# Two engines on the turned banks, output banks of their own in the last turns, and row loads ahead of row stores

### What is the reference?

```python
def step(S, inp):                       # S is 32x32 for each head
    qt, kt, vt, at, gft = inp
    S1 = S + at[..., :, None] * einsum('bhk,bhkv->bhv', kt, S)[..., None, :]
    S2 = jnp.exp(gft)[..., None] * S1
    S3 = S2 + at[..., :, None] * einsum('bhk,bhkv->bhv', kt, S2)[..., None, :] + kt[..., :, None] * vt[..., None, :]
    o = einsum('bhk,bhkv->bhv', qt, S3)
    return (S3, o)
_, o = jax.lax.scan(step, S0, ...)      # over 8192 rows
out3 = jnp.stack([z, z, o], axis=2).reshape(B, 3 * N, H, HD)
out = out3[:, -N:]
```

### Which lines change?

1. Of the 8 banks of the turned inverse ScalarE reads the even ones, VectorE the odd ones. The one semaphore of bank reads becomes four, one for each bank.
2. In the last two turns and the closing steps (`tail`) the output matmuls write to the two banks of `psD`, in turn for each four steps; the semaphore that releases ScalarE's copy of the state is raised behind the state matmuls, and the outputs of four steps are copied behind the state copy.
3. On SyncE `load_y` of the next part is issued ahead of the stores `out_right` of the part before.

```diff
-                        if p:
-                            out_right(i, p - 1, has_q)
+                    if out and p + 1 < NP:
+                        load_y(i - 2, p + 1)
+                    if make and p:
+                        out_right(i, p - 1, has_q)
                     if out:
                         if p + 1 < NP:
-                            load_y(i - 2, p + 1)
                             load_maps(i - 2, p + 1, out_q)
...
+                def outputs_of_tail():
+                    if tail and k % OB == OB - 1:
+                        n = (jb - (ITEMS - 2) * NP) * (PU // OB) + k // OB
+                        act.wait_ge(o_full, n + 1 + 1)
+                        first = k // OB % 2 * 512
+                        act.activation(osb[...], psD[:, first:first + OB * 2 * HD], ACT.Copy).then_inc(o_read, 1)
...
                     act.activation(by_side(scur[:, (k + 1) % 2]), states, ACT.Copy).then_inc(s_done, 1)
+                    outputs_of_tail()
...
-                    for k in range(NB_BACK):
+                    for k in range(0, NB_BACK, 2):
                         act.wait_ge(lanes, i * NL - NB_BACK + k + 1 + 1)
-                        act.activation(ttr[...], psL[k % 4]..., ACT.Copy).then_inc(lanes_free, 1)
-                    act.wait_ge(lanes_free, i * NL + 3 + 1)
+                        act.activation(*back_tiles(k), ACT.Copy).then_inc(bank_read[k % 4], 1)
+                    banks_read(act, i * (NL // 4))
                     act.sem_inc(tt_ready, 1)
...
+                if solve:                                    # VectorE
+                    dve.wait_ge(y_full, NP * (i - 1) + 1)
+                    for k in range(1, NB_BACK, 2):
+                        dve.wait_ge(lanes, i * NL - NB_BACK + k + 1 + 1)
+                        settle(dve, passed_dve)
+                        dve.tensor_copy(*back_tiles(k)).then_inc(bank_read[k % 4], 1)
...
+                if tail:                                     # TensorE, advance()
+                    last.then_inc(s_full, 1)
+                    if k % OB == 0:
+                        pe.wait_ge(o_read, (jb - (ITEMS - 2) * NP) * (PU // OB) + k // OB + 1)
+                        settle(pe, passed_pe)
                 if out_q:
+                    bank, first = (psD, k // OB % 2 * 512 + k % OB * 2 * HD) if tail else (psP, (k % OB + 2) * 2 * HD)
...
-                last.then_inc(s_full, 1)
+                if not tail:
+                    last.then_inc(s_full, 1)
+                elif k % OB == OB - 1:
+                    last.then_inc(o_full, 1)
```

More of the change, by code:

```diff
@@ L765, in chunks @@
     aq_free = sem("q_products_read")
-    lanes, lanes_free = sem("lane_banks_full"), sem("lane_banks_free")
+    lanes, bank_read = sem("lane_banks_full"), [sem(f"lane_bank_read{b}") for b in range(4)]
     solved, tt_ready = sem("solved"), sem("inverse_ready")
@@ L770, in chunks @@
     s_full, s_done = sem("state_full"), sem("state_ready")
+    o_full, o_read = sem("outputs_full"), sem("outputs_read")
     o_ready, swapped, saved, save_steps = sem("outputs_ready"), sem("state_swapped"), sem("states_saved"), sem("save_steps")
@@ L818, in freed, with uses_before, banks_read, back_tiles @@
         return i * NP + (p - NB + 1 if p >= NB else max(range(p, NP, NB)) - NP + 1)
-    def lanes_before(i):
+    def uses_before(i):
         if isinstance(i, int):
-            return 0 if i == 0 else min(i, ITEMS) * NL - (NB_BACK if i <= ITEMS else 0)
-        return i * NL - NB_BACK
+            return 0 if i == 0 else min(i, ITEMS) * (NL // 4) - (NB_BACK // 4 if i <= ITEMS else 0)
+        return i * (NL // 4) - NB_BACK // 4
+    def banks_read(eng, uses, passed=None):
+        for b in range(4):
+            eng.wait_ge(bank_read[b], uses + 1)
+            if passed is not None:
+                settle(eng, passed)
+    def back_tiles(k):
+        return ttr[:, :, :, 4 * k:4 * k + 4].rearrange("p a u r -> p r (a u)"), psL[k % 4].rearrange("p (r u) -> p r u", r=4)
     def solve_rounds(eng, ch, first, last):
@@ L1000, in read_state @@
                     act.wait_ge(stored_o[b], ((i - 2 - NOQ) * (NP // 2) + (p - 1) // 2 + b) * 16 * HG + 1)
-                if out_q and k % OB == OB - 1:
+                tail = i >= ITEMS if isinstance(i, int) else False
+                if out_q and k % OB == OB - 1 and not tail:
                     done = act.activation(osb[:, b, k - OB + 1:k + 1].rearrange("p u x -> p (u x)"), psP[:, 2 * 2 * HD:(OB + 2) * 2 * HD], ACT.Copy)
@@ L1004, in read_state @@
                         done.then_inc(o_ready, 1)
+                def outputs_of_tail():
[3 more added lines that the diff above has]
+                        first = k // OB % 2 * 512
+                        act.activation(osb[:, b, k - OB + 1:k + 1].rearrange("p u x -> p (u x)"), psD[:, first:first + OB * 2 * HD], ACT.Copy)\
+                           .then_inc(o_read, 1)
+                        if k == PU - 1:
+                            act.wait_ge(o_read, n + 1 + 2 + 1)
+                            act.sem_inc(o_ready, 1)
                 if p or k < PU - 1:
                     act.activation(by_side(scur[:, (k + 1) % 2]), states, ACT.Copy).then_inc(s_done, 1)
+                    outputs_of_tail()
                     return
@@ L1093, in body @@
                     act.wait_ge(y_full, NP * (i - 1) + 1)
-                    for k in range(NB_BACK):
+                    for k in range(0, NB_BACK, 2):
                         act.wait_ge(lanes, i * NL - NB_BACK + k + 1 + 1)
-                        act.activation(ttr[:, :, :, 4 * k:4 * k + 4].rearrange("p a u r -> p r (a u)"),
-                                       psL[k % 4].rearrange("p (r u) -> p r u", r=4), ACT.Copy).then_inc(lanes_free, 1)
-                    act.wait_ge(lanes_free, i * NL + 3 + 1)
+                        act.activation(*back_tiles(k), ACT.Copy).then_inc(bank_read[k % 4], 1)
+                    banks_read(act, i * (NL // 4))
                     act.sem_inc(tt_ready, 1)
@@ L1102, in body @@
                 if make:
-                    act.wait_ge(lanes_free, i * NL + NB_IN + 3 + 1)
+                    banks_read(act, i * (NL // 4) + NB_IN // 4)
                     for k in range(NB_X):
@@ L1108, in body @@
                                        psL[k % 4].rearrange("p (s h r) -> p s h r", s=4, h=HG)[:, :, :, 0:CH], ACT.Copy)\
-                           .then_inc(lanes_free, 1)
-                    act.wait_ge(lanes_free, i * NL + NB_IN + NB_X + 3 + 1)
+                           .then_inc(bank_read[k % 4], 1)
+                    banks_read(act, i * (NL // 4) + (NB_IN + NB_X) // 4)
             def load_weights():
@@ L1136, in _ @@
             dve.wait_ge(states_made, 5 + 1)
-            for s, credit in ((src_free, 2), (exps, 1), (lanes_free, 3), (aq_free, 1), (rows_ready, 1), (s_done, 1), (m_read, 1),
+            for s, credit in ((src_free, 2), (exps, 1), (aq_free, 1), (rows_ready, 1), (s_done, 1), (o_read, 2), (m_read, 1),
                               (stored_o[1], 16 * HG)):
@@ L1256, in body @@
                         if p == 0:
-                            dve.wait_ge(lanes_free, lanes_before(i) + 3 + 1)
+                            banks_read(dve, uses_before(i))
                         solve_rounds(dve, ch, ROUNDS[p], ROUNDS[p + 1])
@@ L1270, in body @@
                     first_state()
-                dve.wait_ge(lanes_free, i * NL + 3 + 1)
+                banks_read(dve, i * (NL // 4), passed_dve)
                 for k in range(NB_IN):
@@ L1291, in _, with advance @@
             MAPS_AT = {7: (0, 0, 0), 8: (0, 0, 4), 9: (0, 4, 4), 13: (1, 0, 0), 14: (1, 0, 4), 15: (1, 4, 4)}
-            def advance(jb, k, out_q):
+            def advance(jb, k, out_q, tail):
                 if k % RB == 0:
@@ L1303, in advance @@
                                             scur[side, k % 2, v], start=True, stop=True)
+                if tail:
[3 more added lines that the diff above has]
+                        settle(pe, passed_pe)
                 if out_q:
+                    bank, first = (psD, k // OB % 2 * 512 + k % OB * 2 * HD) if tail else (psP, (k % OB + 2) * 2 * HD)
                     for h, side in enumerate(sides):
-                        y = 2 * HD * (k % OB + 2) + h // 2 * HD
-                        last = nc.tensor.matmul(psP[side.start:side.start + CH, y:y + HD], mb[side, k, h // 2, HD:RWQ],
+                        y = first + h // 2 * HD
+                        last = nc.tensor.matmul(bank[side.start:side.start + CH, y:y + HD], mb[side, k, h // 2, HD:RWQ],
                                                 scur[side, k % 2, h // 2 * HD:(h // 2 + 1) * HD], start=True, stop=True)
-                last.then_inc(s_full, 1)
+                if not tail:
+                    last.then_inc(s_full, 1)
+                elif k % OB == OB - 1:
+                    last.then_inc(o_full, 1)
             def body(i, has_q, make, solve, out, out_q, next_q):
@@ L1316, in body @@
```

(11 more changed lines are left out.)

### What did one profiled run look like?

The page is one execution under the profiler, slowest core; times in us unless marked ns, Lnnn a source line. Parts: engine busy times, 40 slices in busy tenths (PEclk is TensorE's granted clock), DMA queues, the critical chain, the costliest instruction groups (busy, mean ns, idle before and its releaser), DMA issues. The chain is left out here.

```text
span 3989.8 us, 216208 instructions
## 1 busy us (share of the span) xinstructions
PE 3421.1 (86%) x96308; PEld 2322.1 (58%) x96308; DVE 2421.7 (61%) x4274; ACT 1915.0 (48%) x4641; POOL 647.8 (16%) x321
## 2 busy tenths in 40 slices
PE   6999999999434999999999988888889888887878
PEld 3443344444234777777776766766767676665643
DVE  5555535344587977787786796867768677720023
ACT  4655645455222555555544545545545554433234
POOL 4667655556300000000000000000000000000000
PEclk9999999999666999999998999989889898867568
DMA  3333323332453654655554554645546465422223
GB/s 116 109 110 120 130 86 127 100 107 99 138 180 106 216 196 172 213 197 174 204 184 167 197 188 164 205 146 190 167 152 207 150 196 172 144 79 82 69 77 105
DMA packets 334634, 592.89 MB, mean 149 GB/s; under 512 B 93491, under 2 KB 178783, under 8 KB 334293
## 3 DMA queue, kind: packets, MB, share of 16 engines
q1 hardware_dynamic: 329433, 582.60, 44.5%
q10 hardware_dynamic: 4988, 7.76, 0.6%
HBM read 279.53 MB, written 277.17 MB: 140 GB/s over the span
## 5 line engine op out<-in xcount | busy, mean ns | idle before, releaser
L1006 ACT ACTIVATE c_scur<-c_psP 128x64 f32<-128x64 f32 x2047 | 457.4, 223 | 1133.4 <-PE c_psP L1307 605.3
L1302 PE MATMUL c_psP<-c_scur,c_mb 64*32 64x64 f32 (+1 forms) x16512 | 795.2, 217 | 151.8 <-ACT c_scur L1006 74.8
L1302 PEld LDWEIGHTS c_psP<-c_scur,c_mb 64*32 64x32 f32 x16512 | 526.4, 113 | 454.5 <-issue 365.3
L1329 PE MATMUL c_psD<-c_lqx,c_rr 32*32 32x48 f32 x16384 | 445.6, 217 | 175.9 <-DVEq L1205 152.7
L1329 PEld LDWEIGHTS c_psD<-c_lqx,c_rr 32*32 32x32 f32 x16384 | 347.0, 112 | 234.8 <-issue 191.4
L986 POOL COPY c_save<-c_save 128x64 f32<-128x64 f32 x34 | 10.6, 313 | 2693.0 <-ACTq L1013 2690.2
L834 DVE TENSOR_TENSOR c_tmp<-c_tl 128x120 f32<-128x120 f32 (+14 forms) x480 | 408.0, 850 | 54.6 <-DVE c_rec L1224 40.5
L1329 PE MATMUL c_psC<-c_lqx,c_r 32*32 32x24 f32 x16384 | 408.7, 190 | 11.6 <-issue 11.6
L836 DVE TENSOR_TENSOR c_tl<-c_tl,c_tmp 128x120 f32<-128x120 f32 (+14 forms) x480 | 408.5, 851 | 16.6
L1362 PE MATMUL c_psM<-c_ysb,c_ld 32*64 32x48 f32 x16384 | 380.0, 234 | 0.5 <-issue 0.5
L1342 PE MATMUL c_psY<-c_rc,c_tt 32*32 32x48 f32 x16384 | 322.2, 223 | 55.8 <-DMA c_rc<-rec_scr 44.3
(11 more groups left out here) (198 smaller groups left out, 5201.2 us busy)
## 6 DMA issues: line engine op xcount, KB each, us to landing
lv_scr<-c_lv SPq DMA_DIRECT2D x128, 512.0 KB, 6.0
c_ld<-lv_scr SPq DMA_DIRECT2D x128, 512.0 KB
gq_scr<-c_gq SPq DMA_DIRECT2D x128, 384.0 KB, 7.0
rec_scr<-c_rec SPq DMA_DIRECT2D x128, 384.0 KB, 4.8
c_rc<-rec_scr SPq DMA_DIRECT2D x128, 384.0 KB, 3.7
c_gq<-gq_scr SPq DMA_DIRECT2D x128, 384.0 KB
c_src<-src_scr SPq DMA_DIRECT2D x64, 656.0 KB, 6.2
c_src<-src_scr SPq DMA_DIRECT2D x64, 528.0 KB, 6.0
```

The costliest lines, as they stand in the source:

```text
L1006: act.activation(by_side(scur[:, (k + 1) % 2]), states, ACT.Copy).then_inc(s_done, 1)
L1302: last = nc.tensor.matmul(psP[rows, 2 * HD * a + v.start:2 * HD * a + v.stop], mb[side, k, a, 0:HD], scur[side, k % 2, v], start=True, sto ...
L1329: last = nc.tensor.matmul(ps[r, o:o + n], rr[k][r, u], lqx[r, u, x:x + n], start=True, stop=True)
```

### What were the times without the change?

| | before |
|---|---|
| median of 3 runs | 3999.11 us (3997.14 to 4000.43) |
| profiled execution | 3991.56 us, span 3989.8 us |
| PE busy, share of the span | 3421.1 us, 86% |
| DVE, ACT busy | 2421.7 us (61%), 1915.0 us (48%) |
| mean granted TensorE clock | 0.883 |
| granted clock, 1400 to 2000 us | 1.00 |
| granted clock, slice 2790 to 2810 us, which holds an end of a turn | 0.57 |
| granted clock, 3600 to 3800 us | 0.62 |
| c_psP matmuls of 3460 to 3840 us: idle before them until a state copy (L1006) | 53.1 us, 121 waits |
| VectorE idle until a read of the turned inverse (L1096), 15 turns | 168.3 us |
| landing of `c_rc` loads (L868) after issue, median | 3.7 us |

### What happened to the run time?

The edit saved 4.4% of the run time.

The kernel takes 3825.64 us (median of 4 runs, 3821.02 to 3829.65) against 3999.77 us before (3997.14 to 4016.53). The ratio is 0.9556, with a 95% interval of 0.9528 to 0.9584: 174 us less. The profiled execution took 3821.02 us, its span is 3819.2 us, and the mean granted clock of TensorE is 0.916 (0.883 before).

The account below looks back on a forecast made before the run. The prediction took three kinds of waits in TensorE's in-order program in the recurrence: ends of turns 54 us, row loads 34 us, last turns 32 us. Their sum, 120 us, gave 3880 us, range 3835 to 3925 us (8 times in 10).

Parts of the forecast that it names:

- Last turns: Chain-bound steps of the last turns: 0.20 us less in 121 waits, 0.27 us in some 30; about 32 us.
- I count nothing for that: TensorE's granted clock in the recurrence: fewer gaps should rather lift it; no microseconds counted.
- Ends of turns: Copies of the turned inverse, read by two engines: 13.8 us becomes about 10.3 us, 3.4 us 16 times, 54 us.
- Row loads: TensorE's 44.3 us of waits for rows, mostly in turns with outputs: loads issued first remove some 34 us.
- The other side: Denser stretches draw a lower mean clock, 0.88 to about 0.84, giving back 140 us: 4020 us; chance of slower 0.03.

### Why was the prediction wrong?

3880 us was forecast, with 3835 to 3925 us as the range; 3825.64 us was measured. The direction was as said, and the waits fell in the three places that were named. One term of the sum was sized far too small, that of the last turns, and what the sum counted at nothing, the granted clock, is what made it small.

- **Last turns (the last two turns and the 16 closing steps, 383 us): forecast 32 us, measured 80 us with this part alone, and this is the miss.** The step that failed is "I count nothing for that", said of the granted clock. The arithmetic of one step held: at half clock a step that is bound by its chain went from 1.05 to 0.84 us, as 0.20 us of output matmuls no longer hold back the state copy. But with the waits cut, TensorE's clock rose too: in the whole change the mean granted clock of this stretch went from 0.63 to 0.87, and the stretch from 382.8 to 300.4 us (82.4 us, with two ends of turns in it). That made the steps shorter that were filled with TensorE's own work, of which the prediction had said that they keep their length. Three runs show it. With the outputs' banks and the early semaphore alone, the kernel took 80 us less (ratio 0.9811). With nothing of the change, but 16 small matmuls without use put into six steps of each part and into each closing step, where TensorE waits for the state, it took 72 us less (ratio 0.9821), with the clock of the stretch at 0.96. With the outputs in their new banks but the state still released behind the output matmuls, the wait of 0.41 us stayed, the clock was 0.58, and nothing was gained (ratio 1.002). So the main cause of a gain that was larger than forecast is the granted clock of the last turns, which TensorE's many short waits had held at a mean of 0.63.
- **What of it is wait and what is clock.** With the new output banks and the early semaphore alone, the stretch was 75.6 us shorter: 61.7 us is busy time of TensorE, which had the same 8816 instructions and the clock at 0.86, and 13.9 us is idle time. The forecast had 32 us of idle time and nothing else. The useless matmuls gave 67.6 us in the stretch although they left every link of the chain in place. The three parts of the change, each alone, took off 80, 50 and 58 us, 188 us in sum, and together 174 us.
- **Ends of turns: forecast 3.4 us each, 54 us in all; measured 2.7 us at the end of turn 7 (13.75 to 11.1 us), 38 us over all 16 (236 to 198 us).** The mechanism was right: ScalarE's reads in a row held up VectorE's masked copies, and VectorE had the time to help. The size was off. The eight banks were forecast to need about 4 us, at TensorE's pace of 1.06 us for two; from the first read to the first masked copy it is 4.6 us. The last read starts 3.3 us behind the first one, and the sum left out its own length, 1.02 us on VectorE, and the 0.26 us behind it. Nor did all later work move with the ends: with nothing changed but the reads by two engines, from the end of turn 1 to that of turn 15 the 14 ends were 33 us shorter and the whole 21.5 us (2189.2 to 2167.7 us). That kernel took 50 us less (ratio 0.9875, 0.9856 to 0.9893), and of this some is again clock in the last turns, where the stretch was 16 us shorter and its two ends 5 us.
- **Row loads: forecast 34 us; measured 58 us alone (ratio 0.9862, 0.9845 to 0.9878).** The queue did stand behind the store that waits for VectorE's last masked copy of the part, for 9.3 us in the part at 2837 us, with the next part's loads behind it. The waits fell from 44.3 to 4.0 us. The prediction took it that the loads at the starts of turns had a share of 10 us in them that would stay; they had next to none. But waits that go are not all gained: with the loads first and nothing else changed, TensorE's idle time in turns 8 to 15 fell by 23.2 us and its busy time for the same instructions by 34.2 us, with the clock up from 0.93 to 0.98 and from 0.90 to 0.93. Here too the clock gave more than the waits.
- **The other side** (denser work draws a lower clock, 4020 us) did not come about: with the whole change the clock rose from 0.93 to 0.97 in turns 8 and 9, from 0.90 to 0.93 in turns 10 to 15 and from 0.63 to 0.87 behind them, and in turns 2 to 7 it was 0.98 where it had been 0.99 (and 0.98 too in the kernels that left these turns as they were).

The forecast time was 54 us too high, and not by one term only: in the recurrence from the end of turn 1 on, TensorE's idle time fell by 52.4 us and not by 120 us, and its busy time fell by 115.6 us. Not all of the latter is clock: at an end of a turn, with the clock at 1.00 before and after, the busy time fell by 1.6 us (11.40 to 9.81 us). That the forecast came as near as 54 us is in part luck, as waits that were counted too high stood in for a clock that was not counted.

The prediction had the evidence before it: the clock of 0.57 in a slice with an end of a turn and 0.62 in the last turns, against 1.00 where TensorE was densest. It named the direction ("fewer gaps should rather lift it") and gave it no microseconds. The Trainium skill puts it in one sentence ("TensorE: Matmul & The Clock Gate", Part 1): "the default state is throttled, and activity releases the throttle." The trace agrees with its second half: matmuls that compute nothing of use, put into idle time, took the stretch from 0.63 to 0.96. By that page of the Trainium skill the two levels are 1.2 and 2.4 GHz. The clock records of these traces hold 0.50 and 1.00 of full speed and nothing between, and what stands between the two for a stretch is a mean over both.

### What carries over to other kernels?

Where a stretch shows a low granted clock and TensorE has many short waits (here 0.41 us in a step of 1.05 us, at 0.63), a small cut of the wait can lift the clock of most of the stretch: price all TensorE-bound work of the stretch at both clock levels before summing up waits. To test it, put matmuls that need nothing into the waits; if the time falls and the clock rises, the clock was a limit. In a queue that issues in order, look for the entry that waits longest and put what others need soon ahead of it.

### What did the runs show that was not expected?

- More work made the kernel faster: 1792 more matmuls in the last turns, and 72 us less. Before, the clock there was between 0.50 and 0.73 in stretches of 20 to 60 us, although the waits that the trace shows between the chained steps were short, 0.41 us in a step of 1.05 us.
- Cutting 0.27 us from every fourth step of the last turns, with the wait of 0.41 us kept in each step, gave nothing at all (ratio 1.002): the clock of the stretch was 0.58 in place of 0.63.
- In the closing steps, which hold only the chain and the outputs, the clock fell to its lower level after the change as well: it was 1.00 from 3646 to 3650.4 us, with steps of 0.72 us and waits of 0.29 us, and 0.50 behind it (state matmuls at 3651 us last 0.43 us for 8, and 0.32 us at 3441 us), with waits of 0.19 us.
- The copies of the turned inverse take long for their size on both engines. Their output is written in a turned order, element by element 128 bytes apart, and ScalarE took 1.06 us and VectorE 1.02 us for 128x512 elements out of PSUM, where ScalarE's copy of 128x512 products to `dstk` took 592 ns and VectorE's operation on 128x512 elements of PSUM in the first phase 691 ns. That the order of the output makes the difference was not tried.
